# A recommender kernel on one core: the last user group's mix, scale and parts placed two blocks of logits later

## The chip, the cores and the metric

The kernel runs on one core of one Trainium2 chip. The metric is the device time of one execution in microseconds (us). A program counts as faster or slower than another by the ratio of their times.

## The reference

2,048 users have 200 item ids each in a history, and 50 retrieved item ids each. The item table has 12,500 rows of 512 float32 numbers. What is computed, cut to what matters:

```python
pooled = seq_emb.sum(axis=1) / denom              # mean of the history's rows, zeros masked
user_rep = pooled @ W_rec.T + b_rec
retrieved = item_embeddings[retrieved_indices].mean(axis=1)
gate = sigmoid(concatenate([user_rep, retrieved], axis=1) @ gate_W.T + gate_b)
fused = gate * user_rep + (1.0 - gate) * retrieved
logits = fused @ proj_W.T + proj_b                # 512 wide to 12,500 items
```

The output is a float32 array of users by 12,500 items.

## The kernel before

**Two halves.** In the first half the histories are turned into counts and pooled by matrix products, group after group of 512 users. In the second half the logits are made. Every float32 operand of a product is split into a high and a low float16 part, after a scale that is a power of two, and a product is three float16 products (high by high, high by low, low by high).

**Blocks of logits.** The list STEPS orders the second half: a step n is one block, 128 users by 500 items. It takes 12 matmuls of 128x500 into one of five PSUM banks (L1347), and block n may start only when the evictions have freed the bank of block n - 5. A strip is 500 columns of the projection. There are 75 turns of strips: turns 0 to 24 serve user groups 0 and 1 (eight blocks to a turn), turns 25 to 49 serve group 2 and turns 50 to 74 serve group 3 (four blocks to a turn). Turn t for 25 and up begins at step 200 + 4(t - 25), so turn 46 begins at step 284, turn 47 at 288, turn 48 at 292; group 3's first block is step 300. The last step is 399.

**A strip's parts.** While turn t - 1 is being multiplied, the strip of turn t is split: its high part on ScalarE (high_strip, L1128) at the first step of turn t - 1, and its low part on VectorE (low_strip, L778) one step later. Each turn's first block waits for its strip's low part.

**Evictions and stores.** VectorE takes the blocks out of PSUM two at a time, after every odd step (L965 for both at once; L970 twice where the two banks don't lie side by side), with scale and bias. Four blocks fill one of three row slots, and ScalarE's queue issues the store of a filled slot at the steps that leave the remainder 2 when divided by 4 (store_rows, L1136); the slot is written again 12 blocks later.

**A group's dense part.** Between blocks, the user vectors of groups 1 to 3 are made. The table LOGITS says for each group behind which step each piece stands: twelve pieces of products (L1252), then the mix, which is two VectorE operations (L748 multiplies by the gate, L751 adds the retrieved mean), the square of the result on ScalarE (L1081), the sum of the squares on TensorE (fsum, L1312), eight small VectorE operations that make the scale (L1386 to L1400), the high part of the fused vectors on ScalarE (L1091), and their low part on VectorE (flow, L765). For groups 2 and 3 the second half of the mix, and with it the square, stand one step after the first half. Each engine runs its instructions in the order written. Within one step, ScalarE does the group's work ahead of the strip's high part:

```python
dense_step(n, LOGITS)                      # ScalarE: square, high part of fused
if n in strip_steps["high"]:
    high_strip(strip_steps["high"][n])
if n >= ROWS + 2 and n % ROWS == 2:
    store_rows(n // ROWS - 1)
```

and VectorE does a step's eviction, then the strip's low part, then the scale, then the mix and the low part of the fused vectors:

```python
low_strip(made)
dense_scales(n, LOGITS)
dense_parts(n, LOGITS)
```

Group 3's table has mix=279, fsum=285 and flow=287 before. So L748 stands behind step 279, L751 and the square behind step 280, and step 280 is also where ScalarE makes the high part of turn 46's strip. No gathers and no additions of retrieved rows are left on GpSimd and VectorE in this stretch; they end earlier.

Of the kernel before, what the change touches and what calls it, by code (L numbers as in the profile page):

```python
# [53 lines left out]
            mix=26, fsum=28, flow=29),  # L54
    1: dict(pool=34, pieces=(36, 36, 37, 37, 39, 39, 40, 40, 46, 46, None, None), square=41, sum=42, high=43, low=43,
            diff=44),
# [3 lines left out]
    2: dict(pool=109, pieces=(112, 114, 116, 118, 126, 127, 128, 129, 139, 141, 143, 145), square=130, sum=132, high=133,  # L60
            low=135, diff=136, mix=147, fsum=152, flow=154),
    3: dict(pool=173, pieces=(176, 178, 180, 182, 256, 257, 258, 259, 271, 273, 275, 277), square=261, sum=263, high=265,
            low=267, diff=270, mix=279, fsum=285, flow=287),
}


# [1377 lines left out]
```

## Time and profile before

| what | us |
|---|---|
| median of 3 executions | 2144.74 |
| lowest and highest of them | 2144.72, 2148.8 |
| the profiled execution's own time | 2148.14 |
| its span, first to last instruction | 2146.4 |
| TensorE matmuls busy | 2070.6 |
| VectorE busy | 1561.6 |
| ScalarE busy | 816.9 |
| GpSimd busy | 1130.4 |

Busy times are those of one profiled execution and overlap, so they don't add up to the span. What lies between the span and the execution's own time (1.74 us) is ahead of the first instruction and behind the last. Times in the trace are counted from the span's start.

### The profile page before, as it was taken

The numbers are of one execution on the slowest core, as the hardware profiler recorded it, in microseconds if no ns is written. First come the engines' busy times: TensorE is split into PE (matmuls) and PEld (weight loads), VectorE is DVE, ScalarE is ACT, GpSimd is POOL, SyncE is SP. The second block draws the span as 40 slices with busy tenths as digits, with TensorE's granted clock in tenths as the row PEclk, the third lists the DMA queues.
The fourth block names the chain that finished last, engine by engine and source line by source line (L and its number), as shares of the span: only waits on it lengthen the run. The fifth ranks groups of instructions, "written<-read, shape, count | busy, mean of one in ns | idle before, by whom it ended". The sixth has DMA issues, their size and how long they took to land.

```text
span 2146.4 us, 32011 instructions
## 1 busy us (share of the span) xinstructions
PE 2070.6 (96%) x12722; PEld 1065.9 (50%) x12722; DVE 1561.6 (73%) x1673; ACT 816.9 (38%) x1009; POOL 1130.4 (53%) x830
## 2 busy tenths in 40 slices
PE   5679999999999999999999999999999999999999
PEld 4555555555555555444444444444444444444444
DVE  8999999888878877544577777787868864544544
ACT  6866676445544545435212112232211122221121
POOL 6674562888688855657366766766766500000000
PEclk9559999999999999999999999999999999999999
DMA  9999997999899988879589999887999964576665
GB/s 319 333 234 290 288 320 256 308 253 255 242 273 240 252 293 287 305 245 338 172 294 329 310 318 311 298 277 259 328 317 348 365 240 153 192 233 234 221 224 183
DMA packets 222050, 586.82 MB, mean 273 GB/s; under 512 B 21840, under 2 KB 121040, under 8 KB 218576
## 3 DMA queue, kind: packets, MB, share of 16 engines
q1 hardware_dynamic: 91424, 264.21, 36.3%
q0 software_dynamic: 77632, 218.16, 35.9%
q10 hardware_dynamic: 52848, 102.41, 12.6%
q8 instruction: 103, 1.69, 0.3%
q14 instruction: 43, 0.35, 0.0%
HBM read 448.21 MB, written 136.48 MB: 272 GB/s over the span
## 4 chain that ended last, share of the span: by engine, by line
PE 81%; DVE 7%; POOL 6%; ACT 3%; issue 2%; DVEq 1%; DMA 1%; ACTq 0%
PE banks_ps L1347 46%; PE banks_ps L1240 24%; PE banks_ps L1222 6%; PE banks_ps L1252 6%; POOL gathered L589 4%; POOL gathered L567 2%; ACT counts L1005 2%; DVE row_hots L687 2%; DVE keys L689 2%; ACT counts L999 1%; DMA gathered<-emb,ret_rows 0%; DVE ring L694 0%; DVE recip L704 0%; PE banks_ps L1270 0%; DVE counts L751 0%
## 5 line engine op out<-in xcount | busy, mean ns | idle before, releaser
L1240 PE MATMUL banks_ps<-mid,ring 128*128 128x512 f16 x3136 | 725.6, 380 | 1.7 <-issue 1.7
L567 POOL DMA_INDIRECT gathered<-emb,ret_rows x460 | 569.3, 1238 | 288.1 <-DVE gathered L732 129.8
L1347 PE MATMUL banks_ps<-counts,mid 128*128 128x500 f16 x2400 | 509.8, 375 | 2.4 <-DVE counts L778 2.4
L1347 PE MATMUL banks_ps<-counts,keys 128*128 128x500 f16 x2400 | 510.5, 374 | 0.0
L1240 PEld LDWEIGHTS banks_ps<-mid,ring 128*128 128x128 f16 x3136 | 292.6, 98 | 307.5 <-issue 4.6
L589 POOL DMA_INDIRECT gathered<-emb,ret_rows x184 | 347.1, 1886 | 131.6 <-ACT ring L1013 61.8
L965 DVE SCALAR_TENSOR_TENSOR ring<-banks_ps,out_scale,counts 128x1000 f32<-128x1000 f32 x160 | 201.2, 1258 | 264.3 <-PE banks_ps L1347 262.9
L1347 PEld LDWEIGHTS banks_ps<-counts,mid 128*128 128x128 f16 x2400 | 233.9, 98 | 275.6 <-DVE counts L778 2.9
L687 DVE TENSOR_TENSOR row_hots<-pair_columns,keys 128x2048 f16<-128x2048 f16 x256 | 313.1, 1223 | 77.0 <-PE banks_ps L1222 75.8
L1347 PEld LDWEIGHTS banks_ps<-counts,keys 128*128 128x128 f16 x2400 | 231.7, 97 | 269.5 <-DVE counts L778 0.2
L1222 PE MATMUL banks_ps<-keys,row_hots 128*128 128x98 f16 x4096 | 284.5, 226 | 57.6 <-DVE keys L689 43.0
L1128 ACT ACTIVATE counts<-counts,strip_scale 128x2000 f16<-128x2000 f32 x75 | 147.0, 1961 | 494.9 <-PE banks_ps L1347 353.7
L1222 PEld LDWEIGHTS banks_ps<-keys,row_hots 128*128 128x128 f16 x4096 | 253.8, 108 | 137.3 <-DVE keys L689 57.0
L999 ACT ACTIVATE counts<-banks_ps 128x392 uint8<-128x392 f32 x512 | 236.6, 491 | 195.6 <-PE banks_ps L1222 194.9
L1023 ACT ACTIVATE mid<-counts 128x1024 f16<-128x1024 uint8 x196 | 205.9, 1054 | 162.5 <-PE banks_ps L1240 161.8
L689 DVE TENSOR_TENSOR keys<-pair_columns,keys 128x1568 f16<-128x1568 f16 x256 | 248.2, 970 | 0.0
L732 DVE TENSOR_TENSOR gathered<-gathered 128x1024 f32<-128x1024 f32 x159 | 195.0, 1226 | 53.9 <-PE banks_ps L1240 36.2
L778 DVE SCALAR_TENSOR_TENSOR counts<-counts,strip_scale 128x2000 f16<-128x2000 f32 x75 | 172.1, 2295 | 4.7 <-ACT counts L1128 2.6
L567 POOL DMA_INDIRECT counts<-emb,ret_rows x108 | 132.5, 1227 | 61.7 <-issue 28.3
L1119 ACT ACTIVATE counts<-counts 128x2000 f32<-128x2000 f32 x25 | 46.7, 1867 | 134.2 <-PE banks_ps L1347 134.2
L1252 PE MATMUL banks_ps<-counts 128*128 128x512 f16 x384 | 87.8, 379 | 0.0
L970 DVE SCALAR_TENSOR_TENSOR ring<-banks_ps,out_scale,counts 128x500 f32<-128x500 f32 x80 | 57.2, 735 | 28.3 <-PE banks_ps L1347 27.4
(129 smaller groups left out, 874.6 us busy)
## 6 DMA issues: line engine op xcount, KB each, us to landing
logits<-ring ACTq DMA_DIRECT2D x99, 1000.0 KB, 6.7
ring<-emb_parts SPq DMA_DIRECT2D x147, 512.0 KB, 6.1
counts<-proj_t SPq DMA_DIRECT2D x75, 1000.0 KB, 5.7
counts<-emb SPq DMA_DIRECT2D x14, 1792.0 KB, 10.6
emb_parts<-ring SPq DMA_DIRECT2D x49, 512.0 KB, 6.1
mid<-emb SPq DMA_DIRECT2D x46, 512.0 KB, 8.2
counts<-proj_b SPq DMA_DIRECT2D x75, 250.0 KB, 4.6
gathered<-emb,ret_rows POOLq DMA_INDIRECT x660, 6.5
```

The source lines that it names most:

```text
L567: pool.indirect_dma_start(slots[group][:, a], None, source, column(block, r * SLOT + a))\
L589: pool.indirect_dma_start(to, None, source, column(block, n), compute_op=ALU.add).then_inc(landed, 16)
L687: dve.tensor_tensor(row_hots[:, n % 2], cols.broadcast_to((P, 8, P, 2)), rk.broadcast_to((P, 8, P, 2)), ALU.is_equal)
L689: dve.tensor_tensor(chunk_hots[:, n % 2], cols[:, :, 0:NQ].broadcast_to((P, 8, NQ, 2)), ck.broadcast_to((P, 8, NQ, 2)), ALU.is_equal).then ...
L732: dve.tensor_tensor(slots[total], slots[total], slots[more], ALU.add).then_inc(added, 1)
L965: dve.scalar_tensor_tensor(rows[:, r % ROW_SLOTS, v - 1:v + 1], banks_ps[:, first:first + 2, 0:W], one, both, ALU.mult, ALU.add).then_inc( ...
L999: act.activation(counts_v[:, g % 2, :, k * QUAD:(k + 1) * QUAD], count_ps[:, q % COUNT_BANKS, 0:QUAD * NQ].rearrange("p (u c) -> p c u", u ...
L1023: act.activation(cvt[:, p % CVT], counts_v[:, g % 2, 2 * i:2 * i + 2], ACT.Copy).then_inc(cvt_made, 1)
L1222: last = pe.matmul(to, row_hots[:, slot, pair * 2 + part, :, v], chunk_hots[:, slot, pair * 2 + part, :, v], start=(part == 0), stop=(part ...
L1240: last = pe.matmul(pooled_ps[:, m], ring_v[:, p % RING, c, part, m * P:(m + 1) * P], cvt[:, p % CVT, c], start=(i == 0 and c == 0 and part ...
L1252: done = pe.matmul(to, weights[:, w, k, m * P:(m + 1) * P], x, start=(first and k == 0 and at == 0), stop=(last and k == KH - 1 and at == 2))
L1347: last = pe.matmul(banks_ps[:, logit_bank(n), 0:W], fused[g // 2][:, f, k, at_user:at_user + P], strip_parts[:, t % 2, w, k, :], start=(k ...
```

## The change

Three numbers of the table for group 3 move by two. The two halves of the mix and the square go from steps 279, 280 and 280 to 281, 282 and 282; the sum of squares, the scale and the high part of the fused vectors go from 285 to 287, and their low part from 287 to 289. The amount of work is the same.

```diff
     3: dict(pool=173, pieces=(176, 178, 180, 182, 256, 257, 258, 259, 271, 273, 275, 277), square=261, sum=263, high=265,
-            low=267, diff=270, mix=279, fsum=285, flow=287),
+            low=267, diff=270, mix=281, fsum=287, flow=289),
```

On VectorE, behind the eviction of blocks 278 and 279 (the first row): the two L970 rows evict blocks 280 and 281, L778 is the low part of turn 46's strip, L786 its output scale, and L748 and L751 are the mix.

```order
 L965 SCALAR_TENSOR_TENSOR ring<-banks_ps,out_scale,counts 128x1000
+L970 SCALAR_TENSOR_TENSOR ring<-banks_ps,out_scale,counts 128x500 x2
+L778 SCALAR_TENSOR_TENSOR counts<-counts,strip_scale 128x2000
+L786 TENSOR_SCALAR out_scale<-fused_unscale,strip_unscale 128x1
 L748 TENSOR_TENSOR counts<-counts,row_hots 128x2048
 L751 TENSOR_TENSOR counts<-counts 128x2048
-L970 SCALAR_TENSOR_TENSOR ring<-banks_ps,out_scale,counts 128x500 x2
-L778 SCALAR_TENSOR_TENSOR counts<-counts,strip_scale 128x2000
-L786 TENSOR_SCALAR out_scale<-fused_unscale,strip_unscale 128x1
```

Two evictions and turn 46's low part now come ahead of the mix instead of behind it.

On ScalarE, from the last gate piece of group 3 (L1065, step 277) to the high part of the fused vectors (L1091): L1081 is the square, the first L1128 is the high part of turn 46's strip and the second that of turn 47's, and L1136 is the issue of a store.

```order
 L1065 ACTIVATE row_hots<-banks_ps,b_gate_t,keys 128x512
 L1136 DMA logits<-ring 128x4x500
+L1128 ACTIVATE counts<-counts,strip_scale 128x2000
 L1081 ACTIVATE counts,fused_sq<-counts 128x2048
-L1128 ACTIVATE counts<-counts,strip_scale 128x2000
-L1136 DMA logits<-ring 128x4x500
-L1128 ACTIVATE counts<-counts,strip_scale 128x2000
+L1136 DMA logits<-ring 128x4x500
+L1128 ACTIVATE counts<-counts,strip_scale 128x2000
+L1136 DMA logits<-ring 128x4x500
 L1091 ACTIVATE mid<-counts,fused_scale 128x4x512
```

The square now stands behind turn 46's high part and ahead of the store of blocks 276 to 279 and of turn 47's high part; one store more (blocks 280 to 283) is issued ahead of L1091.

On VectorE, from the last scale operation (L1400) to the low part of the fused vectors (L765): the first L965 evicts blocks 286 and 287 before and 288 and 289 now, and L778 is the low part of turn 48's strip.

```order
 L1400 TENSOR_SCALAR fused_unscale<-expo 128x1
 L965 SCALAR_TENSOR_TENSOR ring<-banks_ps,out_scale,counts 128x1000
+L778 SCALAR_TENSOR_TENSOR counts<-counts,strip_scale 128x2000
+L786 TENSOR_SCALAR out_scale<-fused_unscale,strip_unscale 128x1
 L765 SCALAR_TENSOR_TENSOR mid<-counts,fused_scale,mid 128x4x512
-L965 SCALAR_TENSOR_TENSOR ring<-banks_ps,out_scale,counts 128x1000
-L778 SCALAR_TENSOR_TENSOR counts<-counts,strip_scale 128x2000
-L786 TENSOR_SCALAR out_scale<-fused_unscale,strip_unscale 128x1
```

Turn 48's low part is now ahead of L765 instead of behind it. On TensorE the one matmul of the sum (L1312) moves behind block 287. GpSimd's and SyncE's orders are as before.

## Rows read from the trace of the kernel before

**Rows 1.** The page's first line.
```profile
span 2146.4 us, 32011 instructions
```

**Rows 2.** TensorE's waits: line, who was waited for, us in total, times, longest.
```profile
PE banks_ps L1347 <- DVE counts L778: 2.4, 1, 2.4
```

**Rows 3.** The chain that ended last, in order of time: start us, us, what.
```profile
1828.72 5.08 PE banks_ps L1347 x24
...
1853.07 288.84 PE banks_ps L1347 x1368
```

**Rows 4.** Timeline around step 280: start us, us, instruction [idle before, releaser].
```profile
1828.34 15.09 PEld L1347 LDWEIGHTS banks_ps<-counts,mid 128*128 128x128 f16 x72
1828.56 15.36 PE L1347 MATMUL banks_ps<-counts,mid 128*128 128x500 f16 x72
...
1833.89 1.26 DVE L965 SCALAR_TENSOR_TENSOR ring<-banks_ps,out_scale,counts 128x1000 f32<-128x1000 f32 x1 [6.44 <-PE banks_ps L1347]
...
1835.24 2.29 DVE L748 TENSOR_TENSOR counts<-counts,row_hots 128x2048 f32<-128x2048 f32 x1
1837.79 2.29 DVE L751 TENSOR_TENSOR counts<-counts 128x2048 f32<-128x2048 f32 x1 [0.25 <-issue]
1840.00 1.38 DVE L970 SCALAR_TENSOR_TENSOR ring<-banks_ps,out_scale,counts 128x500 f32<-128x500 f32 x2
1840.12 1.91 ACT L1081 ACTIVATE counts<-counts 128x2048 f32<-128x2048 f32 x1 [10.58 <-DVE counts L751]
1840.23 0.38 ACTq L1136 DMA_DIRECT2D logits<-ring  x1
...
1842.03 3.97 ACT L1128 ACTIVATE counts<-counts,strip_scale 128x2000 f16<-128x2000 f32 x2
1844.01 2.30 DVE L778 SCALAR_TENSOR_TENSOR counts<-counts,strip_scale 128x2000 f16<-128x2000 f32 x1 [2.63 <-ACT counts L1128]
...
1846.36 6.70 PE L1347 MATMUL banks_ps<-counts,mid 128*128 128x500 f16 x24 [2.44 <-DVE counts L778]
...
1852.90 0.17 PE L1312 MATMUL banks_ps<-fused_sq,ones_f 128*128 128x1 bf16 x1
...
1852.93 27.39 PE L1347 MATMUL banks_ps<-counts,mid 128*128 128x500 f16 x129
```

**Rows 5.** Windows behind the wait: busy us per engine, granted clock, DMA share, GB/s.
```profile
1846.30:1848.00 1.70, 1.64 (x4) 0.58 (x5) 1.46 (x3) 0.00 (x0) 0.00 (x0) 0.50 0.35 39
1848.00:1850.00 2.00, 2.00 (x8) 0.85 (x7) 0.02 (x1) 0.00 (x0) 0.00 (x0) 0.66 0.95 338
1850.00:1853.00 3.00, 3.00 (x17) 1.40 (x16) 0.00 (x0) 0.00 (x0) 0.00 (x0) 1.00 0.48 179
```

**Rows 6.** Timeline at a later strip whose two evictions are apart.
```profile
1893.66 0.74 DVE L970 SCALAR_TENSOR_TENSOR ring<-banks_ps,out_scale,counts 128x500 f32<-128x500 f32 x1 [1.70 <-PE banks_ps L1347]
1894.32 2.29 DVE L778 SCALAR_TENSOR_TENSOR counts<-counts,strip_scale 128x2000 f16<-128x2000 f32 x1
...
1896.71 0.21 DVE L786 TENSOR_SCALAR out_scale<-fused_unscale,strip_unscale 128x1 f32<-128x1 f32 x1
```

**Rows 7.** Timeline around the scale and the fused vectors' high part.
```profile
1856.77 0.21 DVE L786 TENSOR_SCALAR out_scale<-fused_unscale,strip_unscale 128x1 f32<-128x1 f32 x1
1857.12 0.16 DVE L1386 TENSOR_SCALAR expo<-banks_ps 128x1 int32<-128x1 int32 x1
...
1858.95 2.00 ACT L1091 ACTIVATE mid<-counts,fused_scale 128x2048 f16<-128x2048 f32 x1 [12.95 <-DVEq L758]
...
1860.86 1.95 ACT L1128 ACTIVATE counts<-counts,strip_scale 128x2000 f16<-128x2000 f32 x1
```

**Rows 8.** Timeline at group 2's scale, a short wait of TensorE.
```profile
1483.96 0.16 PE L1330 MATMUL banks_ps<-strip_sq,ones_f 128*128 128x1 bf16 x1 [0.46 <-DVEq L758]
```

**Rows 9.** Window behind that short wait, columns as in rows 5.
```profile
1484.00:1486.00 2.00, 2.00 (x11) 0.95 (x12) 2.00 (x2) 1.63 (x1) 1.72 (x1) 1.00 0.97 350
```

**Rows 10.** The 99 stores of four blocks (L1136): from issue to landing.
```profile
DMA to landing us min/median/max: 4.2/6.7/13.7
```

## Prediction, made before the result was known

> **What bounds the kernel now.** I read the chain that ended last first, from its end backwards. From 1853.07 us to the end it is 1,368 matmuls of logits in one unbroken piece of 288.84 us [rows 3]: whatever makes TensorE reach that piece earlier comes off the time one for one, as nothing but TensorE is on the chain behind it. Then I asked who TensorE waited for in the logits. Of all 4,800 logit matmuls there is one wait, of 2.4 us, for the low part of a strip [rows 2]. The timeline shows which: block 284, the first of turn 46, at 1846.36 [rows 4].
>
> **Why it waits.** Follow the starts in [rows 4]. VectorE evicts blocks 278 and 279 at 1833.89, mixes at 1835.24 and 1837.79; ScalarE's square waits 10.58 us for the mix, starts at 1840.12, and the high part of turn 46's strip, written behind it, starts at 1842.03; the low part starts at 1844.01, and block 284 at 1846.36. The strip had been ready to be split since block 279 ended, so the high part was late only because it stood behind the square.
>
> **What the wait costs.** The 72 matmuls of blocks 278 to 283 start at 1828.56 and last 15.36 us; without the last one's 0.37 that is 14.99 us for 71 intervals, 0.2111 each, 2.533 a block and 5.07 for 24 matmuls (the chain has 5.08 for such a pair [rows 3]). Block 284 was thus due at 1828.56 + 72 x 0.2111 = 1843.76. It started 2.60 late. Its pair of blocks then took until 1852.93 [rows 4]: 6.57 us, where 5.07 and 0.03 for the sum's matmul (1852.90 to 1852.93) were due, 1.47 more. The windows say why: the granted clock is 0.50 behind the wait (the 1.2 GHz level), 0.66 on average in the next 2 us, and 1.00 from 1850 on [rows 5]. TensorE had stood still just before it fell. Block 286 is therefore 2.60 + 1.47 = 4.07 us late, and all after it.
>
> **The change, part by part.** No instruction is added or removed, so only places in the queues count. Call the time of block 284 without a wait D = 1843.76.
>
> First, turn 46. The high part no longer has the square ahead of it; it can start when block 279 is done, about 1834, and takes 1.98 (1842.03 to 1844.01 [rows 4]). The low part follows the eviction of block 281. Evictions start 0.27 after the next block's first matmul (1833.89 against 1828.56 + 24 x 0.2111 = 1833.62), so that of 281 starts at 1838.69 + 0.27 = 1838.96; in the later strip with evictions apart the low part follows 0.66 behind and the output scale 2.39 behind that [rows 6]: 1839.62 and 1842.01. From the low part's start to the matmul it frees are 2.35 us (1844.01 to 1846.36), so TensorE is served at 1841.97, 1.79 ahead of D. The wait goes.
>
> Second, what is late next. The mix, now behind the output scale, starts 0.35 after it, as the scale's first operation does [rows 7]: 1842.36. By the spacings of [rows 4] the square starts 4.88 later, 1847.24; turn 47's high part 1.91 later, 1849.15; its low part 1.98 later, 1851.13; and TensorE is served at 1853.48. Block 288 is due at D + 10.13 + 0.03 = 1853.92. The margin is 0.44, or 0.22 measured to the weight load, which starts 0.22 ahead of the first matmul [rows 4]. Also behind the mix is the eviction of 282 and 283: 4.76 after the mix starts, 1847.12, ending at 1848.38; the first block that needs their banks is 287, due at 1851.36, so this is covered by 3.0 us.
>
> Third, the scale at step 287. The eviction of 286 and 287 starts at 1854.19; the scale's first operation 1.35 later, as the mix behind an eviction [rows 4], 1855.54; the high part of the fused vectors 1.83 behind, 1857.37; turn 48's high part 1.91 behind [rows 7], 1859.28; its low part 1861.26; TensorE is served at 1863.61. Block 292 is due at 1853.92 + 10.13 = 1864.05: again 0.44, or 0.22 to the weight load. The fused low part, now behind that strip's, starts 2.74 later (2.39 + 0.35) at 1864.0 and ends at about 1866.4, 18 us ahead of block 300, which needs it; the evictions of 290 and 291 behind it need to be done by blocks 295 and 296, at 1871.7 and later, so it costs nothing.
>
> Fourth, the DMAs. The store of blocks 276 to 279 is issued behind the square: 0.11 after its start, 1847.35, not 1840.23. Its row slot is written again by the eviction at 1859.26, which leaves 11.9 us; landings are 4.2, 6.7 in the median, 13.7 at most [rows 10]. SyncE's loads follow VectorE's low parts, which come earlier than before for turn 46. I count nothing.
>
> **The two small margins**, bounded. Not met by some tenths, each would be a stop of that size. The nearest row is a stop of 0.46 us at group 2's scale [rows 8], behind which the granted clock stays 1.00 [rows 9]; so a small miss costs its own length. I take zero, since the spacings are those of the same instructions in the same order; the other end is 0.5 lost.
>
> **The sum.** -2.60 - 1.47 = -4.07. For the profiled execution: 2148.14 becomes 2144.07, its span of 2146.4 [rows 1] 2142.33. That execution is 3.4 us above the median of the runs shown, of which one is as high; this spread is not explained by anything at this place, where starts follow TensorE's own pace, so I take the difference over: 2144.74 - 4.07 = 2140.67, 0.19% less. About 0.2%, 4.3 us, is what a measurement of this kernel can tell from no change, so this forecast lies just inside it.
>
> **Rivals.**
>
> *The clock term is not there.* If in most executions the clock doesn't fall behind this stop, only 2.60 is to be had: 2142.1. For it: the trace is one execution, and 0.46 us of stop left the clock alone [rows 8, 9]. Against it: 2.44 us of stop [rows 4] was followed by 0.50 [rows 5]. The Trainium skill, TensorE: Matmul & The Clock Gate, Part 1, What's actually happening, says that the number of slow matmuls of one and the same kernel differs from run to run, and advises not to fit a particular count. By it the sum would lie between -2.60 and -4.07; no run so far shows the second case.
>
> *The stop moves.* If the chain mix, square, high, low is slower than its spacings by more than the margin, TensorE stops at block 288 or 292. To undo the gain a new stop would have to be as long as the old, with a fall of the clock: 2.6 over the margin. A chain that doesn't reach 0.5 over it leaves -3.6, 2141.2; one that undoes all of it ends at 2144.7. For it: the margins are a tenth of the chain. Against: the same instructions on engines that have little else to do here.
>
> *The time doesn't follow.* The two shorter runs lie 3.4 below the profiled one. Should they not contain this stop, there is nothing to gain: 2144.7. Against: every start in the chain hangs on TensorE's pace or on the instruction ahead.
>
> *Slower.* The late store. If it lands after 1859.26, the eviction of 288 and 289 waits for its slot, and the low part of turn 48 behind that. With that eviction starting at L, its 1.26 us [rows 4] and the 2.35 serve TensorE at L + 3.61. The saving is gone when block 292 is 2.6 late with a fall of the clock: at 1866.65, so L = 1863.0, 15.7 us after issue; at 20 us block 292 is 6.9 late, and with the clock's 1.47 the kernel 4.3 slower, about 2149.0. The longest landing so far is 13.7 [rows 10], so little speaks for it.
>
> **How the numbers follow.** The full gain, -3.6 to -4.3 (the clock's term may be a little larger elsewhere): 0.66. No clock term: 0.16. No gain, by either road: 0.14. Slower: 0.04. Faster by over 0.2% needs the upper edge of the first case; with the runs' spread of 4 us between executions I give that 0.28. Within 0.2%: 0.68. Slower by over 0.2%: 0.04. The predicted time is that of the first case, 2140.7. Its own range is 2140.4 to 2141.2; the range that leaves out 2 in 10 takes in the second rival's 2142.1 and reaches up to no gain, 2144.8, and down to 2139.8.
>
> **What would show it.** Right: no wait of the logits' matmuls for L778, granted clock 1.00 from 1840 on, the square between turn 46's and turn 47's high part, blocks 278 to 399 unbroken. First step wrong: block 284 still late. Second or third wrong: a wait at block 288 or 292, some 10 or 20 us behind D. Fourth wrong: VectorE waiting for a store ahead of block 289's eviction. The forecast is wrong altogether if the stop is gone and the span is not shorter.

## The result, and the profile after

The changed kernel takes 2143.23 us in the median of 20 executions, the kernel before 2147.55 in the median of 20 made with them. The ratio over all these executions is 0.9981, with a 95% interval of 0.9975 to 0.9987 (the two medians alone give 0.9980): 0.19% faster, 4.1 us of 2147.55, and just inside the 0.2% that was called no change, which the interval reaches beyond on one side. The forecast was 2140.7 us, in a range of 2139.8 to 2144.8, or a ratio of 2140.67 / 2144.74 = 0.9981. The absolute figure is 2.5 us off because the median of the three executions known then lies 2.8 under the median of twenty.

The page of the profiled execution after begins as follows; [rows 1] is its counterpart.

```profile
span 2141.5 us, 32011 instructions
```

The span is 4.9 us shorter. To see how much of this belongs to the change I measure the **tail**: from the first matmul of block 278 to the start of the last eviction. Ahead of block 278 both programs are the same. The last eviction of before, from the timeline of VectorE:

```profile
2142.00 1.26 DVE L965 SCALAR_TENSOR_TENSOR ring<-banks_ps,out_scale,counts 128x1000 f32<-128x1000 f32 x1 [3.78 <-PE banks_ps L1347]
```

and that of after:

```profile
2137.11 1.26 DVE L965 SCALAR_TENSOR_TENSOR ring<-banks_ps,out_scale,counts 128x1000 f32<-128x1000 f32 x1 [3.78 <-PE banks_ps L1347]
```

Block 278 begins at 1828.56 before [rows 4] and at 1827.74 after (below). The tail is 313.44 before and 309.37 after: 4.07 shorter. The other 0.82 us of the span were won ahead of block 278, where nothing was changed.

The waits of TensorE after (line, who was waited for, us in total, times, longest) no longer have an entry for the logits (L1347); the one of [rows 2] is gone, and none has come. The waits of L1330 and L1312 below stand in the trace of before with the same lengths.

```profile
PE banks_ps L1222 <- DVE keys L689: 47.2, 58, 3.2
PE banks_ps L1222 <- ACT counts L999: 14.6, 14, 1.6
PE banks_ps L1209 <- DVEq L677: 9.1, 1, 9.1
PE banks_ps L1240 <- ACT mid L1023: 1.7, 1, 1.7
PE banks_ps L1330 <- DVEq L758: 0.5, 1, 0.5
PE banks_ps L1312 <- ACT counts L1081: 0.2, 1, 0.2
```

The chain that ended last, in order of time, goes through without a break, but for the sum's one matmul, where [rows 3] broke off behind the piece of 1828.72 and began again at 1853.07:

```profile
1827.91 25.33 PE banks_ps L1347 x120
1853.24 283.77 PE banks_ps L1347 x1344
```

The timeline of the same place, which answers to [rows 4] and [rows 7]:

```profile
1827.74 25.50 PE L1347 MATMUL banks_ps<-counts,mid 128*128 128x500 f16 x120
...
1833.09 1.96 ACT L1128 ACTIVATE counts<-counts,strip_scale 128x2000 f16<-128x2000 f32 x1 [4.37 <-PE banks_ps L1347]
...
1838.73 2.29 DVE L778 SCALAR_TENSOR_TENSOR counts<-counts,strip_scale 128x2000 f16<-128x2000 f32 x1
...
1841.46 2.29 DVE L748 TENSOR_TENSOR counts<-counts,row_hots 128x2048 f32<-128x2048 f32 x1
1843.92 2.29 DVE L751 TENSOR_TENSOR counts<-counts 128x2048 f32<-128x2048 f32 x1 [0.17 <-issue]
...
1846.24 1.91 ACT L1081 ACTIVATE counts<-counts 128x2048 f32<-128x2048 f32 x1 [11.19 <-DVE counts L751]
1846.25 1.59 ACTq L1136 DMA_DIRECT2D logits<-ring  x2
...
1848.15 1.95 ACT L1128 ACTIVATE counts<-counts,strip_scale 128x2000 f16<-128x2000 f32 x1
...
1850.13 2.30 DVE L778 SCALAR_TENSOR_TENSOR counts<-counts,strip_scale 128x2000 f16<-128x2000 f32 x1 [0.57 <-ACT counts L1128]
...
1853.11 27.18 PE L1347 MATMUL banks_ps<-counts,mid 128*128 128x500 f16 x128
...
1858.47 1.26 DVE L965 SCALAR_TENSOR_TENSOR ring<-banks_ps,out_scale,counts 128x1000 f32<-128x1000 f32 x1 [2.00 <-PE banks_ps L1347]
1860.42 2.30 DVE L778 SCALAR_TENSOR_TENSOR counts<-counts,strip_scale 128x2000 f16<-128x2000 f32 x1 [0.70 <-ACT counts L1128]
```

Turn 46's high part starts at 1833.09, as soon as block 279 is done, and the square no longer delays it. The square's own wait now holds back turn 47's high part, which starts at 1848.15, but the low part behind that is still done in time for block 288. The eviction at 1858.47 was ended in its wait by TensorE, not by the late store. The windows over the former stop (columns as in [rows 5]) have TensorE busy all the time at a granted clock of 1.00:

```profile
1840.00:1844.00 4.00, 4.00 (x20) 1.84 (x19) 3.62 (x4) 0.00 (x0) 0.00 (x0) 1.00 0.46 124
1844.00:1848.00 4.00, 4.00 (x20) 1.85 (x19) 3.38 (x2) 1.75 (x1) 0.00 (x0) 1.00 0.54 210
```

### The profile page after: what moved, and what is told of

Read it like the earlier page. It is cut to its first block, busy times and chain, and to the rows that moved or that the text cites. A ratio compares the mean times of both kernels' runs of the same rounds, so it can differ in the third digit from the quotient of the medians.

```text
span 2141.5 us, 32011 instructions
## 1 busy us (share of the span) xinstructions
PE 2063.5 (96%) x12722; PEld 1060.0 (49%) x12722; DVE 1561.3 (73%) x1673; ACT 816.1 (38%) x1009; POOL 1136.2 (53%) x830
## 4 chain that ended last, share of the span: by engine, by line
PE 81%; DVE 7%; POOL 6%; ACT 3%; issue 2%; DMA 1%; DVEq 1%; SPq 0%
PE banks_ps L1347 46%; PE banks_ps L1240 23%; PE banks_ps L1252 6%; PE banks_ps L1222 6%; POOL gathered L589 4%; DVE row_hots L687 2%; POOL gathered L567 2%; ACT counts L1005 2%; DVE keys L689 2%; ACT counts L999 1%; DMA mid<-emb 1%; DVE ring L694 1%; DMA gathered<-emb,ret_rows 0%; DVE recip L704 0%; PE banks_ps L1270 0%
## 5 line engine op out<-in xcount | busy, mean ns | idle before, releaser
L1347 PE MATMUL banks_ps<-counts,keys 128*128 128x500 f16 x2400 | 510.5, 374 | 0.0
L1347 PE MATMUL banks_ps<-counts,mid 128*128 128x500 f16 x2400 | 508.2, 374 | 0.0
L965 DVE SCALAR_TENSOR_TENSOR ring<-banks_ps,out_scale,counts 128x1000 f32<-128x1000 f32 x160 | 201.2, 1257 | 259.7 <-PE banks_ps L1347 258.7
L1347 PEld LDWEIGHTS banks_ps<-counts,mid 128*128 128x128 f16 x2400 | 233.1, 97 | 272.3
L1347 PEld LDWEIGHTS banks_ps<-counts,keys 128*128 128x128 f16 x2400 | 231.6, 97 | 269.6 <-DVE counts L778 0.2
L1222 PE MATMUL banks_ps<-keys,row_hots 128*128 128x98 f16 x4096 | 279.6, 224 | 62.0 <-DVE keys L689 47.2
L1128 ACT ACTIVATE counts<-counts,strip_scale 128x2000 f16<-128x2000 f32 x75 | 147.0, 1961 | 496.8 <-PE banks_ps L1347 347.2
L1222 PEld LDWEIGHTS banks_ps<-keys,row_hots 128*128 128x128 f16 x4096 | 249.1, 106 | 141.7 <-DVE keys L689 61.6
L778 DVE SCALAR_TENSOR_TENSOR counts<-counts,strip_scale 128x2000 f16<-128x2000 f32 x75 | 172.1, 2295 | 3.3 <-PE banks_ps L1240 1.8
L970 DVE SCALAR_TENSOR_TENSOR ring<-banks_ps,out_scale,counts 128x500 f32<-128x500 f32 x80 | 57.2, 735 | 30.8 <-PE banks_ps L1347 30.0
```

The lines of the kernel that those rows point to most:

```text
L965: dve.scalar_tensor_tensor(rows[:, r % ROW_SLOTS, v - 1:v + 1], banks_ps[:, first:first + 2, 0:W], one, both, ALU.mult, ALU.add).then_inc( ...
L1222: last = pe.matmul(to, row_hots[:, slot, pair * 2 + part, :, v], chunk_hots[:, slot, pair * 2 + part, :, v], start=(part == 0), stop=(part ...
L1347: last = pe.matmul(banks_ps[:, logit_bank(n), 0:W], fused[g // 2][:, f, k, at_user:at_user + P], strip_parts[:, t % 2, w, k, :], start=(k ...
```

## The experiments

The theory: the stop at block 284 comes from the square on ScalarE's queue ahead of turn 46's high part, and its price is the stop and the fall of the clock behind it. Each experiment is read by its tail, in which a tenth of a microsecond can be seen, in one trace per kernel; whole times spread by 4 to 8 us between executions of one kernel. An unbroken tail is 309.37. Ratios and diffs are against the kernel before.

### The square alone behind the high part

```diff
-                    if "mix" in place and place["mix"] + (1 if g > 1 else 0) == at:
+                    if "mix" in place and place["mix"] + (1 if g > 1 else 0) == at and g < NG - 1:
                         square_fused(g)
...
                 if n in strip_steps["high"]:
                     high_strip(strip_steps["high"][n])
+                if n == LOGITS[NG - 1]["mix"] + 1:
+                    square_fused(NG - 1)
```

> The table stays as before (mix 279, fsum 285, flow 287); only ScalarE's square of group 3 is written behind the high part of turn 46's strip at step 280 instead of ahead of it. The ruler in all these runs is the tail: from the first matmul of block 278 to the start of the last eviction, 313.44 us before and 309.37 after. My theory (the square ahead of the high part makes the stop): the high part starts when block 279 ends, turn 46's low part follows the second of the two evictions behind the mix, 0.66 after 1840.64 in the times of before, and TensorE is served at 1843.65, where block 284 is due at 1843.76 and its weight load at 1843.55; so no stop or one of 0.1, no fall of the clock, tail 309.4 to 309.5, ratio to before 0.998. Rival (VectorE's mix ahead of the strip's low part makes the stop): the stop stays, tail 312 to 313.4, ratio 1.000.

Measured: ratio 0.9980, interval 0.9971 to 0.9989. From the timeline (line numbers behind L1109 are two higher in this kernel):

```profile
1825.74 20.43 PE L1349 MATMUL banks_ps<-counts,mid 128*128 128x500 f16 x96
1831.09 1.96 ACT L1128 ACTIVATE counts<-counts,strip_scale 128x2000 f16<-128x2000 f32 x1 [4.37 <-PE banks_ps L1349]
...
1837.30 1.91 ACT L1081 ACTIVATE counts<-counts 128x2048 f32<-128x2048 f32 x1 [4.24 <-DVE counts L751]
1838.48 2.29 DVE L778 SCALAR_TENSOR_TENSOR counts<-counts,strip_scale 128x2000 f16<-128x2000 f32 x1
...
1840.82 1.06 PEld L1349 LDWEIGHTS banks_ps<-counts,mid 128*128 128x128 f16 x6 [0.20 <-DVE counts L778]
...
2135.10 1.26 DVE L965 SCALAR_TENSOR_TENSOR ring<-banks_ps,out_scale,counts 128x1000 f32<-128x1000 f32 x1 [3.78 <-PE banks_ps L1349]
```

The tail is 2135.10 - 1825.74 = 309.36: the whole gain, with VectorE's order as before and the mix still ahead of the low part. TensorE is served at 1838.48 + 2.35 = 1840.83, where block 284 is due at 1825.74 + 15.20 = 1840.94. Exchanging two instructions on ScalarE is enough to remove the stop, and the rival, that VectorE's mix makes it, falls. But with the mix ahead of the low part the margin at block 284 is only 0.11; in the changed kernel it is 1842.94 - (1838.73 + 2.35) = 1.86.

### The second half of the change alone

```diff
-            low=267, diff=270, mix=279, fsum=285, flow=287),
+            low=267, diff=270, mix=279, fsum=287, flow=289),
```

> Only the second half of the change: fsum 287 and flow 289, the mix stays at 279. My theory: the stop at block 284 stays whole, 2.4 us, and the tail is 313.4 if the clock falls behind it as before, 312.0 if it does not; ratio 1.000. Rival (the later sum, scale and low part carry part of the gain): tail 309.4 to 312, without a fall of the clock showing in it, ratio 0.998 to 0.9995.

Measured: ratio 0.9999, interval 0.9990 to 1.0008.

```profile
1826.12 15.36 PE L1347 MATMUL banks_ps<-counts,mid 128*128 128x500 f16 x72
...
1843.92 11.99 PE L1347 MATMUL banks_ps<-counts,mid 128*128 128x500 f16 x48 [2.44 <-DVE counts L778]
...
1855.78 24.44 PE L1347 MATMUL banks_ps<-counts,mid 128*128 128x500 f16 x115
...
2139.78 1.26 DVE L965 SCALAR_TENSOR_TENSOR ring<-banks_ps,out_scale,counts 128x1000 f32<-128x1000 f32 x1 [3.78 <-PE banks_ps L1347]
```

The stop is the same 2.44, block 284 the same 2.60 late, and the tail 313.66. The 48 matmuls behind the stop take 1855.78 - 1843.92 = 11.86 where 10.13 + 0.03 are due, so the fall of the clock cost 1.70 here and 1.47 in the trace of before. The granted clock behind the stop, by windows:

```profile
1843.90:1845.60 1.70, 1.68 (x7) 0.76 (x8) 1.47 (x2) 0.00 (x0) 0.00 (x0) 0.87 0.32 49
1845.60:1847.60 2.00, 2.00 (x6) 0.76 (x5) 0.00 (x0) 0.00 (x0) 0.00 (x0) 0.50 0.98 354
```

In the trace of before the clock was at 0.50 from the restart on [rows 5]; here it was still at 1.00 when TensorE began again and fell within the next 1.7 us.

### The first half alone

```diff
-            low=267, diff=270, mix=279, fsum=285, flow=287),
+            low=267, diff=270, mix=281, fsum=285, flow=287),
```

> Only the first half of the change: the mix at 281, fsum 285 and flow 287 as before. My theory: the stop at block 284 is gone, but the matmul of the sum now stands behind block 285 and must wait for the square, which ends about 0.45 after it is due; TensorE stops 0.45 once, the clock stays at 1.00, tail 309.8 to 309.9, ratio 0.998. Rival (a stop of any length behind which the clock falls): a further 1.5, tail 311.3, ratio 0.999. Rival of the second half carrying the gain: tail 313.

Measured: ratio 0.9986, interval 0.9977 to 0.9995.

```profile
1828.32 20.43 PE L1347 MATMUL banks_ps<-counts,mid 128*128 128x500 f16 x96
...
1848.97 0.16 PE L1312 MATMUL banks_ps<-fused_sq,ones_f 128*128 128x1 bf16 x1 [0.21 <-ACT counts L1081]
1848.99 31.19 PE L1347 MATMUL banks_ps<-counts,mid 128*128 128x500 f16 x147
...
2138.06 1.26 DVE L965 SCALAR_TENSOR_TENSOR ring<-banks_ps,out_scale,counts 128x1000 f32<-128x1000 f32 x1 [3.78 <-PE banks_ps L1347]
```

The stop at block 284 is gone, and the sum's matmul waits for the square, shown as 0.21; block 286 starts 1848.99 - (1828.32 + 20.27) = 0.40 late, of which 0.03 is the sum's own matmul. The tail is 309.74, 0.37 over the unbroken one, and the clock is 1.00 behind the wait:

```profile
1848.00:1850.00 2.00, 1.79 (x10) 0.69 (x9) 1.11 (x1) 2.00 (x3) 0.00 (x0) 1.00 1.01 379
```

The mix makes the gain; moving the sum with it saves these 0.4 us.

### The mix one step later instead of two

```diff
-            low=267, diff=270, mix=279, fsum=285, flow=287),
+            low=267, diff=270, mix=280, fsum=287, flow=289),
```

> The mix one step earlier than in the change (280, so its second half and the square at 281), fsum 287 and flow 289 as in the change. VectorE's first half of the mix stays ahead of the two evictions and turn 46's low part, the second half comes behind; ScalarE's square stays behind turn 46's high part. My theory: no stop, tail 309.37 as after, ratio 0.998, and the square about 2.3 us earlier than after against the same blocks, so that the margin of turn 47's low part grows from 0.6 to about 2 us. Rival (two whole steps are needed): a stop at block 284 or 288, tail above 310.

Measured: ratio 0.9983, interval 0.9974 to 0.9992.

```profile
1828.54 25.50 PE L1347 MATMUL banks_ps<-counts,mid 128*128 128x500 f16 x120
...
1844.59 1.91 ACT L1081 ACTIVATE counts<-counts 128x2048 f32<-128x2048 f32 x1 [8.73 <-DVE counts L751]
...
1850.29 2.29 DVE L778 SCALAR_TENSOR_TENSOR counts<-counts,strip_scale 128x2000 f16<-128x2000 f32 x1
...
2137.91 1.26 DVE L965 SCALAR_TENSOR_TENSOR ring<-banks_ps,out_scale,counts 128x1000 f32<-128x1000 f32 x1 [3.78 <-PE banks_ps L1347]
```

The tail is 309.37, as after. The square starts 16.05 behind block 278's first matmul, 18.50 after. The margin of turn 47's low part at block 288 grows less than expected: served at 1850.29 + 2.35 = 1852.64, due at 1853.91, so 1.27; from here on the eviction ahead of the low part sets it (it starts at 1849.11, and the high part is done at 1848.44), not the square. At block 292 the margin stays as it was: served at 1861.22 + 2.35 = 1863.57, due at 1853.91 + 10.13 = 1864.04, so 0.47. This version has the greater margin at block 288 alone, and the same time.

### The mix one step earlier

```diff
-            low=267, diff=270, mix=279, fsum=285, flow=287),
+            low=267, diff=270, mix=278, fsum=285, flow=287),
```

> The mix one step earlier than before (278, its second half and the square at 279), all else as before: the square still stands ahead of the high part of turn 46's strip on ScalarE. My theory (what counts is when the square ends, not which of the two is written first): in the times of before the first half of the mix starts at 1829.6, the second behind the eviction of blocks 278 and 279 at 1835.24, the square at 1837.57, the high part at 1839.48, the low part at 1841.46, and TensorE is served at 1843.81, where block 284 is due at 1843.76 and its weight load at 1843.55: a stop of 0.05 to 0.3, no fall of the clock, tail 309.4 to 309.7, ratio 0.998. Rival (the square must stand behind the high part): stop of over 1 us, tail over 310.5.

Measured: ratio 0.9979, interval 0.9969 to 0.9989.

```profile
1828.83 20.50 PE L1347 MATMUL banks_ps<-counts,mid 128*128 128x500 f16 x96
...
1837.85 1.91 ACT L1081 ACTIVATE counts<-counts 128x2048 f32<-128x2048 f32 x1 [8.04 <-DVE counts L751]
...
1841.74 2.30 DVE L778 SCALAR_TENSOR_TENSOR counts<-counts,strip_scale 128x2000 f16<-128x2000 f32 x1 [1.83 <-ACT counts L1128]
...
2138.27 1.26 DVE L965 SCALAR_TENSOR_TENSOR ring<-banks_ps,out_scale,counts 128x1000 f32<-128x1000 f32 x1 [3.78 <-PE banks_ps L1347]
```

The square still stands ahead of the high part (1839.76), and the tail is 309.44, 0.07 over the unbroken one. So it isn't the order in itself that counts, but when the square ends: 2.5 us earlier against the blocks is nearly enough.

### A shorter square

Half of the columns are left out of the sum of squares; the scale is made from the other half.

```diff
+                if g == NG - 1:
+                    act.activation(ret_t[:, 0:2], user_t[:, 0:2], ACT.Square, accum_out=fused_sq[:, g:g + 1])\
+                        .then_inc(fused_squared, 1)
+                    return
```

> The table as before; group 3's square takes only half of its 2048 columns (the other half is left out of the sum of squares, so its scale is made from half of them). The square is shorter by about 0.95. My theory: the stop at block 284 falls from 2.44 to 1.5. With no fall of the clock the tail is 311.0; with the fall as before, 1.5 more, 312.5. It tells whether the clock term belongs to a stop of 1.5 too. Rival (the stop is set by something other than the square's end): tail 313.4 as before.

Measured: ratio 0.9986, interval 0.9977 to 0.9996.

```profile
1831.78 15.36 PE L1351 MATMUL banks_ps<-counts,mid 128*128 128x500 f16 x72
...
1848.73 5.24 PE L1351 MATMUL banks_ps<-counts,mid 128*128 128x500 f16 x24 [1.59 <-DVE counts L778]
...
2142.91 1.26 DVE L965 SCALAR_TENSOR_TENSOR ring<-banks_ps,out_scale,counts 128x1000 f32<-128x1000 f32 x1 [3.78 <-PE banks_ps L1351]
```

The stop is 1.59, block 284 is 1848.73 - (1831.78 + 15.20) = 1.75 late, and the tail is 311.13 = 309.37 + 1.76: the square is 0.85 shorter (1.06 instead of 1.91), the stop is 0.85 shorter, and nothing is lost beside the stop. The window behind it shows why:

```profile
1848.70:1851.00 2.30, 2.27 (x11) 1.09 (x12) 1.47 (x2) 0.52 (x1) 0.00 (x0) 1.00 0.50 94
```

### A longer square

A second square of the same size is made ahead of the first, into an area that is not read again.

```diff
+                if g == NG - 1:
+                    act.activation(user_junk, user_t, ACT.Square)
```

> The table as before; ahead of group 3's square a second one of the same size is made into a spare area (its result is not used). ScalarE is 1.9 later with the high part of turn 46's strip. My theory: stop at block 284 of 4.3 instead of 2.44, tail 313.4 + 1.9 = 315.3 if the clock falls behind it for as long as before, up to 317 if longer; ratio to before 1.001 to 1.002. Rival (slack somewhere else takes it up): tail 313.4.

Measured: ratio 1.0011, interval 1.0001 to 1.0021.

```profile
1827.87 15.36 PE L1349 MATMUL banks_ps<-counts,mid 128*128 128x500 f16 x72
...
1847.47 6.93 PE L1349 MATMUL banks_ps<-counts,mid 128*128 128x500 f16 x24 [4.25 <-DVE counts L778]
...
1854.27 10.93 PE L1349 MATMUL banks_ps<-counts,mid 128*128 128x500 f16 x51
...
2143.33 1.26 DVE L965 SCALAR_TENSOR_TENSOR ring<-banks_ps,out_scale,counts 128x1000 f32<-128x1000 f32 x1 [3.78 <-PE banks_ps L1349]
```

The stop is 4.25, block 284 is 4.40 late, and the pair behind it takes 6.80 where 5.10 are due: 1.70 for the clock. The tail is 315.46 = 309.37 + 4.40 + 1.70 (with rounding). The clock fell after the restart here too (0.73 on average from 1847.40 to 1849.40), and then:

```profile
1849.40:1851.40 2.00, 2.00 (x6) 0.76 (x5) 0.00 (x0) 0.00 (x0) 0.00 (x0) 0.50 0.99 370
```

The second square puts off the high part by 1.80 against block 278 (15.27 behind it instead of 13.47) and the stop is 1.81 longer. What ScalarE does ahead of the high part comes out at TensorE one for one, as it did with half a square.

## Why the prediction was right

**What bounds the kernel.** Held. Block 286 was 4.07 late before and is on time now, and the tail is 4.07 shorter.

**The stop and its price.** The sum of 2.60 and 1.47 is what the tail lost. In four kernels the tail is the unbroken one plus what block 284 is late plus what the clock took: 309.37 + 2.60 + 1.47 before, + 2.60 + 1.70 with the second half alone, + 1.75 + 0 with half a square, + 4.40 + 1.70 with two. The first term follows from the order and the lengths of the instructions ahead of the low part. The second differs by 0.23 between the two traces with the same stop, which is about one matmul more at the lower clock.

**What is late next.** The two small margins were there, and both sufficed. For block 288 the low part's 1850.13 + 2.35 = 1852.48 stands against 1853.11: 0.63, where 0.44 was worked out. The halves of the mix lie 2.46 apart instead of the 2.55 taken from [rows 4], where no wait for a row slot or a bias stands between them now (that this is the reason was not tested), and the mix itself starts 0.08 earlier against block 278. For block 292 it is 1860.42 + 2.35 = 1862.77 against 1863.24: 0.47, where 0.44 was worked out. That a small miss costs its own length and no fall of the clock is what the first half alone showed, with 0.37. The rival's "a tenth of the chain" is a slip: 0.44 is a twenty-fifth of the 11.1 us from the mix to block 288.

**The DMAs.** The store of blocks 276 to 279 was issued behind the square's start, at 1846.25, and cost nothing: the eviction that needs its row slot waited for TensorE. This was not certain, as 12.2 us were left and the longest of the 99 landings in this trace took 13.9. The second store of the x2 is that of blocks 280 to 283, at 1847.41. It stands behind turn 47's high part in ScalarE's order and went out before that part started at 1848.15, as the store at 1840.23 did before turn 46's high part at 1842.03 [rows 4]. So an issue need not wait until the activation written ahead of it has run; what it stood behind was the square with its open wait.

**The rivals.** That the clock term is not there would give 2.60 and a ratio of 0.9988, just outside the interval; the three other kernels without the stop or nearly so (square behind, mix at 280, mix at 278) have 0.9980, 0.9983 and 0.9979, and both traces with a stop of 2.44 have the fall. So it is likely there in most executions; in how many it is missing can't be read from times. That the stop moves: it moved in the kernel with the first half alone, where it cost 0.37, so the sum's two steps are the part of the change that closes this road. That the shorter executions lack the stop: the profiled one of before is a long one and can't tell, but the kernel with the second half alone has the stop in an execution of 2145.97, shorter than its median of 2146.96, and the ratio over 20 and 20 is that of the whole gain. The late store didn't come about.

**The absolute time.** The measured 2143.23 lies outside the forecast's own narrow range, 2140.4 to 2141.2. What was off is the starting point, the median of three, not a term of the sum: of the twenty executions of before five are under 2145, and two of the three known then were among them. That the time still falls into the wide range is luck, as its upper part was there for a lost gain and not for another starting point. With the whole gain lost the time would have been about 2147.5, outside it.

## What to carry to other kernels

When one engine is the bound and waits once, follow the wait back to the instruction that merely stands in front on another engine's queue: here an activation that waited 10.58 us for its operand held one that could have started 8 us earlier (at 1833.9 instead of 1842.03). The price of such a stop is its length and, where the clock falls, the slow stretch behind it; count both, the second as what may or may not come. Having moved the work, redo the same sum for each later block that now has it in front, and move what consumes its result as well.

## What the runs showed of the hardware that was not expected

The fall of TensorE's clock was not in proportion to the stop. At block 284, behind 1.59 us of waiting, the granted clock stayed at 1.00, and behind 2.44 and 4.25 it was at 0.50 (1.2 GHz) for a while that cost 1.47, 1.70 and 1.70: the longer stop paid no more than one of the shorter ones. Nor does the length of the stop alone decide. Near 218 us, among the smaller matmuls of the first half, TensorE waits 2.38 or 2.39 us for VectorE in each of the nine traces. In eight of them the granted clock stays at 1.00 behind it; in the trace with half a square it does not, though the kernels are the same up to there:

```profile
220.00:222.00 2.00, 2.00 (x12) 1.16 (x13) 2.00 (x2) 1.16 (x2) 1.70 (x2) 0.50 0.86 128
```

What decides between the two is shown by no run here.

And a low part that comes in time for the matmul, though not for its weight load, costs nothing that can be seen. With the square alone moved, TensorE was served at 1840.83, 0.11 ahead of block 284's first matmul and 0.10 behind the time at which its weight load was due (1825.53 + 15.20 = 1840.73), and the tail was 309.36. With the mix at 278 it was served at 1841.74 + 2.35 = 1844.09, 0.06 behind the time at which the first matmul was due (1828.83 + 15.20 = 1844.03) and 0.27 behind its weight load's, and lost 0.07.
